# Mixture of experts: routing weights spread by DMA and multiplied on GpSimd, expert weights split on ScalarE and VectorE

## What was changed

The spreading matmul, its operand and its PSUM bank go. The routing weights (f32, no longer split in two parts) are turned on TensorE, stored to DRAM in a row for each expert, and read back by DMA, each row onto 64 partitions, one 1024 KB load in two halves for a pair, two buffers deep. GpSimd multiplies silu of the gate by them, and VectorE then multiplies by the up projection out of PSUM, one product fewer than before. The freed banks make the gate and up banks double. The weights of the next units are rounded on ScalarE and their low part is made on VectorE, in three slots instead of two, ahead of the steps and after every fourth one. The down projection runs three steps behind instead of two. The residual is added on VectorE at the end instead of by 32 matmuls, and the loop over pairs is written out.

```diff
-            k.link(nc.vector.tensor_copy(hi_lo[:, :, 0, :], sel[:, :, :]))
-            tt(hi_lo[:, :, 1, :], sel[:, :, :], hi_lo[:, :, 0, :].bitcast(F32), ALU.subtract).then_inc(comb_ready, 1)
+            tt(sel[:, :, :], sel[:, :, :], inverse[:, :].unsqueeze(2).broadcast_to(wide), ALU.mult).then_inc(comb_ready, 1)
...
-            LAG = 2
-            RING = 4
+        LAG, RING, SLOTS, RAWS = 3, 4, 3, 4
...
+            def load_comb(pair):
+                if pair >= 2:
+                    sp.wait_ge(scaled_ready, (pair - 1) * NG)
+                for a in range(2):
+                    row = comb_rows[2 * pair + a:2 * pair + a + 1, :, :].rearrange("e t p -> e (t p)")
+                    sp.dma_start(comb[MOE_F * a:MOE_F * a + MOE_F, pair % 2, :], row.broadcast_to([MOE_F, TOKENS])).then_inc(comb_loaded[pair % 2], 16)
...
+            for odd in range(2):
+                sp.dma_start(comb_rows[:, odd:TILES:2, :], combT[MOE_E * odd:MOE_E * odd + MOE_E, :, :]).then_inc(rows_stored, 16)
...
-                    nc.gpsimd.tensor_tensor(w_hi[:, slot, :], raw[:, slot, :], one[:, :].broadcast_to([P, W]), ALU.mult).then_inc(w_hi_ready, 1)
-                    return nc.gpsimd.tensor_tensor(w_lo[:, slot, :], raw[:, slot, :], w_hi[:, slot, :].bitcast(F32), ALU.subtract)
...
-                        nc.gpsimd.tensor_copy(spread[:, slot, :, :], half_id[:, bass.ds((i * 2 + s) * 2, 2)].unsqueeze(2).broadcast_to([P, 2, MOE_F])).then_inc(w_ready, 1)
+            for n in range(NG, N):
+                pair, g = n // NG - 1, n % NG
+                if g == 0:
+                    pool.wait_ge(comb_loaded[pair % 2], 32 * (pair // 2 + 1))
+                pool.wait_ge(silu_ready, n + 1)
+                if n >= NG + 2:
+                    pool.wait_ge(hid_ready, n - 1)
+                nc.gpsimd.tensor_tensor(scaled[:, n % 2, :], gate[:, n % 2, :], comb[:, pair % 2, 512 * g:512 * g + 512], ALU.mult).then_inc(scaled_ready, 1)
...
-                        nc.tensor.matmul(c_bank[:, :], spread[:, slot, :, :].rearrange("p a f -> p (a f)"),
-                                         combT[:, 512 * g:512 * g + 512], start=True, stop=True).then_inc(c_ready, 1)
...
-                        nc.tensor.matmul(y_bank[g][:, P * i:P * i + P], x[:, 4 * g + i, :], ident[:, :], start=False, stop=False)
...
+                if n >= 2:
+                    pe.wait_ge(silu_ready, n - 1)
+                split_product(g_bank[n % 2][:, :], (unit % SLOTS, slice(0, P)), hi, lo, True, True).then_inc(g_ready, 1)
+                if n >= 2:
+                    pe.wait_ge(hid_ready, n - 1)
+                split_product(u_bank[n % 2][:, :], (unit % SLOTS, slice(P, 2 * P)), hi, lo, True, True).then_inc(u_ready, 1)
...
+                nc.scalar.activation(w_hi[:, unit % SLOTS, :], raw[:, unit % RAWS, :], ACT.Copy).then_inc(w_hi_ready, 1)
...
+            for n in range(1, N + 1):
+                if n < N:
+                    silu(n)
+                high(n - 1)
+                if n % NG == 3 and n // NG + 2 < UNITS:
+                    round_weights(n // NG + 2)
...
+                nc.vector.tensor_tensor(w_lo[:, unit % SLOTS, :], raw[:, unit % RAWS, :], w_hi[:, unit % SLOTS, :].bitcast(F32), ALU.subtract).then_inc(w_ready, 1)
...
-                        nc.vector.tensor_tensor(hid[:, n % 2, :], gu[:, n % 2, :], c_bank[:, :], ALU.mult).then_inc(hid_ready, 1)
+                nc.vector.tensor_tensor(hid[:, n % RING, :], gated, u_bank[n % 2][:, :], ALU.mult).then_inc(hid_ready, 1)
...
+            for n in range(N + 1):
+                if n < N:
+                    hidden(n)
+                if n:
+                    low(n - 1)
+                if n % NG == 0 and 2 <= n // NG + 1 < UNITS:
+                    weights_rest(n // NG + 1)
...
-                    nc.vector.tensor_copy(x[:, 4 * g:4 * g + 4, :], (t_bank, g_bank, u_bank, c_bank)[g][:, :].rearrange("p (t d) -> p t d", t=4)).then_inc(x_ready, 1)
+                nc.vector.tensor_tensor(x[:, 4 * g:4 * g + 4, :], x[:, 4 * g:4 * g + 4, :], turn_bank[g][:, :].rearrange("p (t d) -> p t d", t=4),
+                                        ALU.add).then_inc(x_ready, 1)
```

More of the change, by code:

```diff
@@ L298 @@
         ffn=dict(wgT=[P, INTER], wuT=[P, INTER], wdT=[P, INTER // P, D], downT=[P, EXPERTS], up=[P, E_CHUNKS, D]),
-        gating=dict(gate_w=[P, MOE_E], bias=[P, MOE_E], half_id=[P, MOE_E]))
+        gating=dict(gate_w=[P, MOE_E], bias=[P, MOE_E]))
     def __init__(self, m, io):
@@ L970, in _, with expert_ffn @@
             statistics(TILES - 1)
-def expert_ffn(nc, io, x, stats, xnT, ident, eps, out, early):
+def expert_ffn(nc, io, x, stats, xnT, ident, eps, out, early, comb_rows):
     with ExitStack() as keep:
-        mk = Memory(nc, keep, "f1")
-        combT = mk.sb("combT", [P, TOKENS], F32R)
-        gate_w, bias, half_id = (early.tensors["gating"][n] for n in ("gate_w", "bias", "half_id"))
+        gate_w, bias = (early.tensors["gating"][n] for n in ("gate_w", "bias"))
         m = Memory(nc, keep, "f1g")
@@ L981, in expert_ffn @@
         score, biased, masked, sel = (m.sb(n, wide) for n in ("score", "biased", "masked", "sel"))
-        hi_lo = m.sb("hi_lo", [P, TILES, 2, MOE_E], F32R)
+        combT = m.sb("combT", [P, TILES // 2, P])
         tour = [m.sb(f"tour{i}", [P, TILES, GROUPS, 4]) for i in range(6)]
@@ L986, in expert_ffn @@
         total, inverse = m.sb("total", [P, TILES]), m.sb("inverse", [P, TILES])
[L987 to L1019, removed]
+        chain, logits_ready, score_ready, comb_ready, comb_turned, comb_kept = (
+            m.sem(n) for n in ("chain", "logits_ready", "score_ready", "comb_ready", "comb_turned", "comb_kept"))
         def gate_vector(dve):
@@ L1325, in program @@
-def program(nc, io, out):
+            tt(sel[:, :, :], sel[:, :, :], inverse[:, :].unsqueeze(2).broadcast_to(wide), ALU.mult).then_inc(comb_ready, 1)
+        m = Memory(nc, keep, "f1e")
+        W = 3 * P
+        NG = TOKENS // 512
+        UNITS = 1 + PAIRS
+        N = UNITS * NG
+        LAG, RING, SLOTS, RAWS = 3, 4, 3, 4
+        g_bank, u_bank = ([m.bank(f"{n}{i}") for i in range(2)] for n in ("g", "u"))
+        y_bank = [m.bank(f"y{i}") for i in range(NG)]
+        norm = Norm(nc, m, x, xnT, ident, eps, stats, banks=[g_bank[0], u_bank[0]])
@@ new lines, in expert_ffn @@
+        logit_bank = comb_bank = [g_bank[1], u_bank[1]]
+        turn_bank = g_bank + u_bank
+        tok_hi, tok_lo = m.sb("tok_hi", [P, TOKENS], F32R), m.sb("tok_lo", [P, TOKENS], F32R)
+        raw = m.sb("raw", [P, RAWS, W])
+        w_hi, w_lo = m.sb("w_hi", [P, SLOTS, W], F32R), m.sb("w_lo", [P, SLOTS, W], F32R)
+        comb = m.sb("comb", [P, 2, TOKENS])
+        gate, scaled, hid = m.sb("gate", [P, 2, 512]), m.sb("scaled", [P, 2, 512]), m.sb("hid", [P, RING, 512])
+        hid_hi, hid_lo = m.sb("hid_hi", [P, RING, 512], F32R), m.sb("hid_lo", [P, RING, 512], F32R)
@@ new lines, in expert_ffn @@
+        yT = m.sb("yT", [P, TOKENS])
+        raw_loaded = [m.sem(f"raw{i}_loaded") for i in range(RAWS)]
+        comb_loaded = [m.sem(f"comb{i}_loaded") for i in range(2)]
+        rows_stored, tok_hi_ready, tok_lo_ready, w_hi_ready, w_ready = (
+            m.sem(n) for n in ("rows_stored", "tok_hi_ready", "tok_lo_ready", "w_hi_ready", "w_ready"))
+        g_ready, u_ready, silu_ready, scaled_ready, hid_ready, hi_ready, lo_ready, hid_used = (
+            m.sem(n) for n in ("g_ready", "u_ready", "silu_ready", "scaled_ready", "hid_ready", "hi_ready", "lo_ready", "hid_used"))
@@ new lines, in expert_ffn, with _, load_weights @@
+        y_kept, turned, x_ready, stored = (m.sem(n) for n in ("y_kept", "turned", "x_ready", "stored"))
+        block = keep.enter_context(nc.Block())
+        @block.sync
+        def _(sp):
+            def load_weights(unit):
+                if unit >= RAWS:
+                    sp.wait_ge(w_ready, unit - RAWS + 1)
+                source = io["pairs"][:, W * (unit - 1):W * unit] if unit else io["shared"]
+                sp.dma_start(raw[:, unit % RAWS, :], source).then_inc(raw_loaded[unit % RAWS], 16)
+            def load_comb(pair):
[4 more added lines that the diff above has]
+                    sp.dma_start(comb[MOE_F * a:MOE_F * a + MOE_F, pair % 2, :], row.broadcast_to([MOE_F, TOKENS])).then_inc(comb_loaded[pair % 2], 16)
+            for unit in range(RAWS):
+                load_weights(unit)
+            sp.wait_ge(comb_kept, 2)
+            for odd in range(2):
+                sp.dma_start(comb_rows[:, odd:TILES:2, :], combT[MOE_E * odd:MOE_E * odd + MOE_E, :, :]).then_inc(rows_stored, 16)
+            sp.wait_ge(rows_stored, 32)
+            load_comb(0)
+            load_comb(1)
+            for pair in range(2, PAIRS):
+                load_comb(pair)
+                if pair + 2 < UNITS:
+                    load_weights(pair + 2)
+            for g in range(NG):
+                sp.wait_ge(x_ready, g + 1)
```

(136 more changed lines are left out.)

199 lines of the change are left out of this document (removed).

## The program it belongs to

```python
def _L1_ffn_ref(hidden_states, gate_w, gate_bias, We_gate, We_up, We_down, Ws_gate, Ws_up, Ws_down):
    E, F, K = (64, 64, 8)                      # experts, width of one, experts per token
    x = hidden_states.reshape(-1, h)
    tidx, tw = _gate(x, gate_w, gate_bias)     # grouped top 8 of 64, weights sum to 2.5
    w_dense = jnp.zeros((T, E), tw.dtype).at[jnp.arange(T)[:, None], tidx].add(tw)

    def body(acc, ws):
        wg, wu, wdn, cw = ws
        hmid = jax.nn.silu(x @ wg) * (x @ wu)
        return (acc + cw[:, None] * (hmid @ wdn), None)
    y, _ = jax.lax.scan(body, jnp.zeros_like(x), (We_gate, We_up, We_down, w_dense.T))
    shared = jax.nn.silu(hidden_states @ Ws_gate) * (hidden_states @ Ws_up) @ Ws_down
    return y + shared
```

## Baseline

| what | value |
|---|---|
| median of three runs | 1034.88 us |
| the profiled execution's own time | 1033.63 us |
| its span | 1031.8 us |
| mean granted TensorE clock | 0.959 |
| PE busy | 903.3 us (88%) |
| DVE busy | 776.4 us (75%) |
| ACT busy | 687.4 us (67%) |
| POOL busy | 182.7 us (18%) |
| DMA, first fortieth of the span | 255 GB/s at 8 tenths busy |
| landing of a 1024 KB load (early_downT) | 8.7 us from issue |
| landing of a 512 KB load (a0s_wk) | 4.4 us from issue |
| landing of a pair's 192 KB of weights (f1e_raw) | 2.4 us from issue |

### One profiled run, no edit

How to read it: one execution, slowest core, us unless ns; L and a number is a source line. 1 busy time by engine, 2 the same in 40 slices (tenths; PEclk the granted TensorE clock), 3 DMA queues, 4 the chain that set the end, 5 groups by cost and what they waited for, 6 DMA issues and landing times. The chain is left out here.

```text
span 1031.8 us, 15933 instructions
## 1 busy us (share of the span) xinstructions
PE 903.3 (88%) x5016; PEld 729.2 (71%) x5016; DVE 776.4 (75%) x1698; ACT 687.4 (67%) x1940; POOL 182.7 (18%) x156
## 2 busy tenths in 40 slices
PE   7989987688879788788877899748999999999997
PEld 4667865577768677677775688637777777777775
DVE  4588863678686877878684788676888888888887
ACT  4788737989898988989893888333444444444444
POOL 0054400000000001000000344201122122122120
PEclk9999989898999999999988999958999999999999
DMA  8000000000000000000000000000000000000001
GB/s 255 1 1 1 2 21 1 1 1 1 1 1 1 2 1 1 1 1 1 1 2 0 1 2 1 19 6 16 15 23 22 16 23 21 17 23 19 19 15 41
DMA packets 10668, 15.38 MB, mean 15 GB/s; under 512 B 2032, under 2 KB 8816, under 8 KB 10224
## 3 DMA queue, kind: packets, MB, share of 16 engines
q1 hardware_dynamic: 10320, 13.95, 4.6%
q10 hardware_dynamic: 288, 0.68, 0.2%
HBM read 13.58 MB, written 1.05 MB: 14 GB/s over the span
## 5 line engine op out<-in xcount | busy, mean ns | idle before, releaser
L793 ACT ACTIVATE f0t_prod<-f0t_ex,f0t_rows 128x128 f32<-128x128 f32 x896 | 267.9, 390 | 0.0
L911 DVE SCALAR_TENSOR_TENSOR f0t_kept<-f0t_prod,f0t_bar 128x1024 f32<-128x1024 f32 x112 | 141.8, 1281 | 72.9 <-ACT f0t_prod L793 72.7
L1236 ACT ACTIVATE f1e_gate<-f1e_g 128x512 f32<-128x512 f32 x132 | 79.0, 599 | 171.5 <-PE f1e_g L1157 171.5
L715 PE MATMUL f0t_weight<-main_ident,f0t_kept 128*128 128x128 f32 x896 | 129.1, 291 | 34.6 <-DVE f0t_kept L911 21.5
L715 PEld LDWEIGHTS f0t_weight<-main_ident,f0t_kept 128*128 128x128 f32 x896 | 112.1, 151 | 47.5 <-DVE f0t_kept L911 27.6
L1281 DVE TENSOR_TENSOR f1e_gu<-f1e_gate,f1e_u 128x512 f32<-128x512 f32 x132 | 90.8, 688 | 49.6 <-PE f1e_u L1157 28.5
L1292 DVE TENSOR_TENSOR f1e_hid_lo<-f1e_hid,f1e_hid_hi 128x512 fp32r<-128x512 f32 x132 | 98.0, 743 | 0.1
L1288 DVE TENSOR_TENSOR f1e_hid<-f1e_gu,f1e_c 128x512 f32<-128x512 f32 x128 | 88.0, 687 | 8.4
L836 POOL TENSOR_TENSOR f0t_prod<-f0t_rows,f0t_ex 128x1024 f32<-128x1024 f32 x16 | 30.3, 1896 | 357.8 <-DVE f0t_kept L911 323.9
L1243 ACT ACTIVATE f1e_hid_hi<-f1e_hid 128x512 fp32r<-128x512 f32 x132 | 82.4, 624 | 1.1 <-DVE f1e_hid L1288 1.1
L699 PE MATMUL f0t_feed<-main_xnT,early_downT 128*128 128x256 f32 x256 | 64.5, 392 | 15.8 <-ACT f0t_act_w L784 15.8
(11 more groups left out here) (218 smaller groups left out, 1957.9 us busy)
## 6 DMA issues: line engine op xcount, KB each, us to landing
f1e_raw<-in_pairs SPq DMA_DIRECT2D x32, 192.0 KB, 2.4
main_x<-in_x SPq DMA_DIRECT2D x1, 1024.0 KB, 11.3
early_downT<-in_downT SPq DMA_DIRECT2D x1, 1024.0 KB, 8.7
early_up<-in_up SPq DMA_DIRECT2D x1, 1024.0 KB, 10.8
out_x<-main_x SPq DMA_DIRECT2D x4, 256.0 KB, 2.8
a0s_wk<-in_Wk SPq DMA_DIRECT2D x1, 512.0 KB, 4.4
a0s_wv<-in_Wv ACTq DMA_DIRECT2D x1, 512.0 KB, 6.2
a0s_wqT<-in_WqT SPq DMA_DIRECT2D x2, 256.0 KB, 7.5
```

Source lines behind the costliest of these rows:

```text
L715: last = nc.tensor.matmul(weight_bank[turn % WEIGHTS][:, P * c:P * c + P], thresholded((half, h))[:, at:at + P], ident[:, :], is_transpose ...
L793: last = nc.scalar.activation(made(unit)[:, SUBKEYS * a:SUBKEYS * a + SUBKEYS], ex[:, n % 2, Y + SUBKEYS * h:Y + SUBKEYS * h + SUBKEYS], A ...
L911: nc.vector.scalar_tensor_tensor(thresholded(unit), made(unit), bar[:, n % 2, h:h + 1], made(unit), op0=ALU.is_ge, op1=ALU.mult, accum_out ...
L1236: nc.scalar.activation(gate[:, n % 2, :], g_bank[:, :], ACT.Silu).then_inc(silu_ready, 1)
```

## Forecast, written ahead of the run

The prediction took TensorE to set the pace of the experts' steps. Steps of 2.16 us give 32 us, residual and head 6 us, 38 us in all, so 997 us, with a range of 984 to 1020 us.

## On the chip

The kernel now needs 4.0% less time.

The changed kernel took 992.82 us, the median of four runs (992.12 to 994.63), against 1035.05 us for the kernel before beside it: a ratio of 0.9601, with a 95% interval of 0.9578 to 0.9623, or 42 us less.

What follows compares the result with a forecast made beforehand.

Steps and rivals of the forecast that it cites:

- 2.16 us each: Experts' routed steps: the time taken for a step, giving 128 times 0.25, 32 us less.
- 6 us to residual and head: Outside the routed steps: 32 residual matmuls gone, 4.2 us, and a shorter gate head, perhaps 2 us.
- one matmul of ten gives up to 38 us: Experts' 128 steps: if TensorE stays the bound, nine matmuls take 2.17 us, or 2.11 without loop-edge pauses, instead of 2.41.
- the product that VectorE loses: VectorE in each experts' step: 0.69 us less work, while GpSimd gets a product in every step.
- pauses at the loop's edges would go: TensorE at the loop's edges: without pauses a step might take some 2.11 us instead of 2.17, an estimate.
- GpSimd's product would hold VectorE's low part up: Experts' steps: GpSimd's product, up to 1.8 us, nearly always overlaps VectorE's low part, then 1.3 us against a mean of 743 ns.
- VectorE's step: VectorE in an experts' step: 0.69 + 1.3 + a quarter of the weights' low part, some 2.2 us.
- the routing load might be late: Rival, 1024 KB load per pair: at 14 us, a pair takes 11.3 instead of 9.6, ending near 1085; slower overall 0.09.

## Looking back

### Why the prediction was right, and where its reasons were not

**The main cause.** TensorE set the pace of the experts' steps before the change, with VectorE close behind, and nearly does after it; it now runs nine matmuls a step instead of ten. But the matmul is worth its time only together with two other parts: VectorE's second product going to GpSimd, and the next weights being split early and off GpSimd. The numbers: leaving the tenth matmul out of the kernel before, alone, gave 5 us. Leaving out VectorE's second product as well gave 15 us. With the weights early too (three slots instead of two, loop written out) it gave 43 us, as much as the whole change's 42, with single banks and a lag of two still in place. From the other side, the changed kernel lost 18 us when it got a tenth matmul back, and 29 us when its weights were split on GpSimd again.

The 43 and the 42 us are not the same microseconds. The stripped kernel leaves the routing out, so that nothing holds VectorE up; its step takes 2.10 us and its start is as slow as before. The changed kernel's step takes 2.14 us, and some 5 us come from the head, the residual matmuls and the end. Not tried: the double banks and the lag of three by themselves, which may be needed now that GpSimd's product lies in the chain, and the change with VectorE's second product kept.

**The sum.** The prediction was 997 us in a range of 984 to 1020; 992.8 us was measured. It gave the steps 2.16 us each (2.14 measured, from 2.42) and 6 us to residual and head, which is about what is left of the 42 us after the steps' 36. That the step came so near is in part luck: nine matmuls at the old 0.241 us each, 2.17 us, hold the pauses of before, and the new kernel has none of those but loses about as much, 0.1 us a step, to low parts that GpSimd holds up. Without that hold-up a step took 2.03 us.

**That one matmul of ten gives up to 38 us, with TensorE as the bound.** The amount was nearly right, the attribution wrong. The step that failed is taking an engine that is 99% busy as one that can give back all that is taken from it. The matmul alone gave 5 us. VectorE at 84% was a close second: TensorE's weight load went from 7.8 to 35.8 us of waiting for the low part, in 240 us, when only the matmul was gone. The prediction counted the product that VectorE loses as an offset to new work; it is a condition of the gain.

**That pauses at the loop's edges would go, for some 8 us (the step of 2.11 us).** They showed as 15 waits of TensorE for "issue", 0.65 us each. Writing out the loop alone changed nothing (ratio 1.0011), since weights that GpSimd had ready too late held TensorE at the same place for nearly as long. The prediction did not see late weights at all, nor price the new place of the split. With the matmul and the product gone and the loop kept, TensorE waited 1.64 us there in each loop of two pairs. Early weights and a written-out loop together gave 7 us to the full kernel of before, and 27 us to the one without the matmul and the product.

**That GpSimd's product would hold VectorE's low part up.** Right, and it costs 12 us: with GpSimd's product cut to 32 of 512 columns the kernel took 977.75 us and the low part fell from 1437 to 685 ns. Two sizes were off, both by little for the sum. GpSimd's product was put at up to 1.8 us by scaling a subtraction with a rounded result, and took 1.31 us; the sum did not use it. The low part was put at 1.3 us and took 1.44 us. VectorE's step was put at 2.2 us, and its low parts follow each other every 2.14 us. The Trainium skill, page "SBUF — State Buffer", section "Who interferes with whom", says that a VectorE instruction with two SBUF inputs contends with a GpSimd instruction that reads SBUF, that the port pair that they share is an exclusive lock, and that the order of issue decides which of the two is blocked. The trace agrees: the 127 low parts that start during GpSimd's product end 0.55 us after it in the median (0.26 to 0.60), and VectorE's product with one input in PSUM stays at 675 ns. With a tenth matmul in the changed kernel the two start at the same moment in some steps, and there GpSimd's product takes some 1.83 us and the low part 0.68.

**That the routing load might be late.** It was not: halves of 512 KB, issued together, landed in 6.4 us in the median and 9.9 at most, against a pair's 8.6 us and two buffers. The DRAM trip shows once, at the first routed step, where VectorE waits 4.0 us for its scaled values and TensorE 0.65 us for VectorE.

### What to carry to other kernels

An engine at 99% gives back only as much as the engines that feed it, and that it feeds, can follow: here 5 us of 29. Before a price is put on removed work, add up the other engines' parts of the same step, and look for the waits that a pause of another kind may be hiding. Side work, such as preparing the next weights, belongs in the order of an engine with slack and one buffer ahead, not in front of an operation in the step's chain: in front of GpSimd's product it cost 29 us. Work given to GpSimd can be paid again on VectorE where VectorE's own operation reads both inputs from SBUF: the low part went from 685 to 1437 ns, and the kernel paid 12 us.

The Trainium skill, page "Perfetto Trace Analysis", section "Identifying the Most-Contended Engine", warns that matmul busy time says little on how near TensorE is to its bound. Here it agrees: TensorE showed 240.00 us busy of 240 both in the changed kernel, with 1008 matmuls, and in the one with the narrow GpSimd product, with 1060.

### What the runs showed that was not expected

The distance between the starts of undisturbed matmuls of the same shape was not one number. Its median in 720 to 960 us (without the distances over 0.26 us) is 0.232 to 0.233 us in the kernel before and the five kernels made from it, and 0.227 us in the three made from the changed kernel; the changed kernel itself, where waits mix in, has 0.230. All of it is at a granted clock of 1.00. On nine matmuls and 128 steps the difference of 0.006 us is about 7 us, so some of the gain may be this. What makes it was not tried and stays open; some records may be missing from a trace, but a median doesn't hang on them. The two families differ in the double gate and up banks, the lag, the place of the weights' split and the traffic of the routing loads; the written-out loop is not it, since three kernels of the first family have that as well.
